# Table matmuls of two chunks spread over three groups of edges, sums added a group later, and a split moved to GpSimd

**Profiler page.** How to read it: one execution, slowest core, us unless ns; L and a number is a source line. 1 busy time by engine, 2 the same in 40 slices (tenths; PEclk the granted TensorE clock), 3 DMA queues, 4 the chain that set the end, 5 groups by cost and what they waited for, 6 DMA issues and landing times.

```text
span 2168.4 us, 75739 instructions
## 1 busy us (share of the span) xinstructions
PE 1986.2 (92%) x27174; PEld 1505.9 (69%) x27174; DVE 1348.9 (62%) x2807; ACT 785.7 (36%) x1451; POOL 1339.7 (62%) x1416
## 2 busy tenths in 40 slices
PE   2799999999999999999999999999999999999997
PEld 2577777676777677777767777777677776777776
DVE  7666566566656665665665666656666566666564
ACT  6343333333333333333333333333333333333321
POOL 7566666666666665666666666666666566666641
PEclk8588888898888888988888888889888888898875
DMA  7333333333333333333333333333333233333311
GB/s 188 69 75 76 67 66 79 70 68 69 74 70 67 69 79 65 70 76 72 68 68 72 73 68 68 77 68 69 76 71 70 63 75 75 67 69 74 70 37 30
DMA packets 233286, 155.88 MB, mean 72 GB/s; under 512 B 147545, under 2 KB 211277, under 8 KB 233083
## 3 DMA queue, kind: packets, MB, share of 16 engines
q1 hardware_dynamic: 162520, 76.34, 15.0%
q0 software_dynamic: 44640, 22.94, 10.1%
q10 hardware_dynamic: 26096, 56.21, 8.7%
HBM read 148.45 MB, written 6.78 MB: 72 GB/s over the span
## 4 chain that ended last, share of the span: by engine, by line
PE 85%; DVE 7%; issue 4%; DVEq 2%; DMA 1%; SPq 1%; ACT 0%; ACTq 0%
PE ps L867 38%; PE ps L842 16%; PE ps L849 10%; PE ps L827 8%; DVE q L1101 5%; PE ps L855 5%; PE ps L850 3%; PE ps L829 3%; DVEq L1106 1%; PE ps L918 1%; DVE f_x L1068 1%; DMA xr<-in_x 1%; DVE acc L1119 1%; ACT q L634 0%; DMA q_table<-q 0%
## 5 line engine op out<-in xcount | busy, mean ns | idle before, releaser
L550 POOL DMA_INDIRECT f_x<-in_x,f_src x1395 | 1328.5, 952 | 765.4 <-issue 399.0
L867 PE MATMUL ps<-qf,qr 125*128 125x320 bf16 x3360 | 793.4, 332 | 0.0
L1101 DVE TENSOR_TENSOR q<-ps,f_sa 128x1008 f32<-128x1008 f32 x522 | 606.0, 1203 | 8.1
L867 PE MATMUL ps<-qr 125*128 125x320 bf16 x1680 | 552.8, 329 | 0.0
L842 PE MATMUL ps<-q,f_x 128*32 128x84 f32 (+1 forms) x12528 | 390.3, 262 | 128.2 <-DVE q L1101 117.9
L867 PEld LDWEIGHTS ps<-qf,qr 125*128 125x128 bf16 x3360 | 346.5, 107 | 168.2
L842 PEld LDWEIGHTS ps<-q,f_x 128*32 128x32 f32 x12528 | 300.7, 118 | 202.8 <-DVE q L1101 132.0
L680 ACT COPY f_z<-ps 128x315 f32<-128x315 f32 x522 | 196.2, 430 | 534.5 <-PE ps L842 534.5
L1119 DVE TENSOR_TENSOR acc<-acc,ps 32x128 f32 x261 | 73.4, 281 | 431.3 <-PE ps L855 431.3
L849 PEld LDWEIGHTS ps<-wz,f_z 128*126 128x126 f32 x2088 | 297.8, 221 | 62.4 <-ACT f_z L680 33.0
L849 PE MATMUL ps<-wz,f_z 128*126 128x32 f32 x2088 | 327.8, 305 | 0.0
(11 more groups left out here) (125 smaller groups left out, 1036.5 us busy)
## 6 DMA issues: line engine op xcount, KB each, us to landing
q<-source_places ACTq DMA_DIRECT2D x168, 320.0 KB
f_rows<-edge_relation SPq DMA_DIRECT2D x261, 144.0 KB
f_rhs<-q_table SPq DMA_DIRECT2D x1560, 9.2 KB
f_x<-in_x,f_src POOLq DMA_INDIRECT x1395
f_rows<-edge_window_row SPq DMA_DIRECT2D x261, 48.0 KB
f_src<-in_src_cols SPq DMA_DIRECT2D x256, 3.0 KB, 1.9
q_table<-q SPq DMA_DIRECT2D x5, 643.1 KB
out<-qr SPq DMA_DIRECT2D x5, 280.0 KB
```

What stands on the lines that cost most here:

```text
L550: return nc.gpsimd.indirect_dma_start(into, None, table, bass.IndirectOffsetOnAxis(ap=index, axis=0))
L867: last = nc.tensor.matmul(table_ps[o % HOTS], f_hot[:, o % HOTS, t * P:(t + 1) * P], x3[a][:, t * HW:(t + 1) * HW], start=(t == 0 and a == ...
L1101: nc.vector.tensor_tensor(f_w[:, k % 2, chunks, 1:NB + 1, :], vq_ps[k % 2][:, chunks, 0:NB].rearrange("p c (b o) -> p c b o", o=1).broadca ...
```

**Starting point.**

- time, median of 3 runs: 2170.03 us (2167.55 to 2170.35)
- profiled execution, its own time: 2170.6 us
- its span: 2168.4 us
- mean granted clock of TensorE: 0.839
- PE (matmuls) busy: 1986.2 us, 92%
- DVE busy: 1348.9 us, 62%
- POOL busy: 1339.7 us, 62%
- ACT busy: 785.7 us, 36%
- chain that ended last: PE 85%, DVE 7%, issue 4%
- DMA, mean: 72 GB/s

**Computes.**

```python
x_src, y = h[src], h[dst]
c = w_comp[etype]                                    # 16 coefficients per edge
xb = jnp.einsum('ei,bio->ebo', x_src, weight)
msg = jnp.einsum('eb,ebo->eo', c, xb)
x_hat = x_src @ A1_w.T + A1_b
y_hat = y @ A2_w.T + A2_b + rel_emb[etype]
a = tanh(relu(sum(x_hat * y_hat, -1) / sqrt(32)))
nei = segment_sum(a[:, None] * msg, dst, num_segments=N)
last_e = segment_max(arange(E), dst, num_segments=N)
curr = h[src[last_e]] @ self_loop_weight
h_new = relu(where(in_deg > 0, nei + curr, 0))
out = layernorm(x + h_new)
```

**Change tried.** In `TAKEN` groups (k % 3 is 0 or 1) the table of a chunk was summed in one piece, three groups ahead. Now groups k % 3 = 0, 1, 2 each do 20 matmuls: the last 20 of the table of k + 4, the first 20 of that of k + 5, and the last 10 of that of k + 4 with the first 10 of that of k + 5. The one-hots are made five groups ahead, and their rows are loaded a group before that. VectorE adds the sums of g - 4 instead of g - 3, and does `last_weights` and `pick` before the wait for tanh. TensorE places before it looks up. The subtractions that split x into three parts are done by GpSimd ahead of its loop, and ScalarE's first copies of the split come earlier.

```diff
-    LEAD = 3
+    LEAD = 5
+    CYCLE = 3
...
             with pool.Else():
+                def leave_x(n, part):
+                    cols = slice(n * NT * D // SPIECE, (n + 1) * NT * D // SPIECE)
+                    pool.wait_ge(x_split, SPIECE * part + n + 1)
+                    nc.gpsimd.tensor_tensor(x_rest[n], xr[:, cols] if part == 0 else x_rest[n], x3[part][:, cols], ALU.subtract).then_inc(x_left, 1)
+
+                pool.wait_ge(tables, TABLES * 16)
+                for part in range(2):
+                    for n in range(SPIECE):
+                        leave_x(n, part)
...
-                if o + VR < NTAKEN:
-                    load_places(turns, o + VR)
-                elif not end:
-                    load_places(turns + 1, o % VR)
...
+                        if taken(i, k + LEAD + 1, peel, end) is not None:
+                            load_places(i + (k + LEAD + 1) // SLOTS, ORDER[(k + LEAD + 1) % SLOTS])
                         if taken(i, k + LEAD, peel, end) is not None:
                             hot(i, k + LEAD, peel, end)
...
-            def table_sum(i, k, peel):
+            def table_sum(i, k, peel, first, end):
                 m = taken(i, k, peel, False)
                 o = ORDER[k % SLOTS]
-                pe.wait_ge(hot_ready, m + 1)
...
-                if not (peel and o < HOTS):
-                    pe.wait_ge(picked, m - HOTS + 1)
-                for t in range(HT):
-                    for a in range(3):
-                        last = nc.tensor.matmul(table_ps[o % HOTS], f_hot[:, o % HOTS, t * P:(t + 1) * P], x3[a][:, t * HW:(t + 1) * HW],
-                                                start=(t == 0 and a == 0), stop=(t == HT - 1 and a == 2))
-                last.then_inc(table_summed, 1)
+                if first == 0:
+                    pe.wait_ge(hot_ready, m + 1)
...
+                    if not (peel and o < HOTS):
+                        pe.wait_ge(picked, m - HOTS + 1)
+                for n in range(first, end):
+                    t, a = n // 3, n % 3
+                    last = nc.tensor.matmul(table_ps[o % HOTS], f_hot[:, o % HOTS, t * P:(t + 1) * P], x3[a][:, t * HW:(t + 1) * HW],
+                                            start=(n == 0), stop=(n == 3 * HT - 1))
+                if end == 3 * HT:
+                    last.then_inc(table_summed, 1)
...
                         scatter(g, k, peel and k < 2)
+                        if not (peel and k < 2):
+                            place(g - 2, k - 2)
                         if not (end and k >= groups - 2):
                             lookup(g + 2, k + 2, row_use(i, k + 2))
-                        if not (peel and k < 2):
-                            place(g - 2, k - 2)
                         if not (peel and k < 1):
                             weigh(g - 1, k - 1)
-                        if taken(i, k + LEAD, peel, end) is not None:
-                            table_sum(i, k + LEAD, peel)
+                        for ahead, first, stop in (((LEAD - 1, HT, 3 * HT),), ((LEAD, 0, 2 * HT),), ((LEAD - 1, 2 * HT, 3 * HT), (LEAD, 0, HT)))[k % CYCLE]:
+                            if taken(i, k + ahead, peel, end) is not None:
+                                table_sum(i, k + ahead, peel, first, stop)
...
+                        last_weights(g, k, peel and k < 2)
                         if not (peel and k < 2):
                             places(g - 2, k - 2, peel and k < 4)
-                        weights(g, k, peel and k < 2)
                         if coming:
                             pick(i, k + 1, peel)
-                        if not (peel and k < 3):
-                            add_h(g - 3, k - 3, base, peel and k == 3)
+                        weights(g, k)
+                        if not (peel and k < 4):
+                            add_h(g - 4, k - 4, base, peel and k == 4)
                         if coming:
                             choose(i, k + 1, peel)
-                        if peel:
-                            for n in range(SPIECE if k < 2 else 0):
-                                leave_x(n, k)
                         spread(g, k)
```

More of the change, by code:

```diff
@@ L126, in build @@
     assert SLOTS % RS == 0 and SLOTS % 2 == 0 and 0 < LASTC <= FC and PLACES <= P and KL <= P and R < QP and QW_ROWS >= WIN and N == NPART * NT == GC * NT and E == GC * GN and N % ZB == 0 and NT % QB == 0 and NT % HB == 0
-    assert QROW <= P and SLOTS % 2 == 0 and HSPAN == 2 * NPART * TB and SLOTS <= ENDG <= 2 * SLOTS and NTAKEN % VR == 0 and NTAKEN % HOTS == 0
+    assert QROW <= P and SLOTS % 2 == 0 and HSPAN == 2 * NPART * TB and SLOTS <= ENDG <= 2 * SLOTS and NTAKEN % VR == 0 and NTAKEN % HOTS == 0 and SLOTS % CYCLE == 0 and all(k % CYCLE < 2 for k in TAKEN) and 3 * NTAKEN == 2 * SLOTS
     assert HCOL + GWIN <= 512 and HWCOL + D <= 512 and HW <= 512
@@ L646, in _, with split_x @@
                     cast_q(n - 2, 2)
+            def split_x(n, part):
+                cols = slice(n * NT * D // SPIECE, (n + 1) * NT * D // SPIECE)
+                if part > 0:
+                    act.wait_ge(x_left, SPIECE * (part - 1) + n + 1)
+                nc.scalar.copy(x3[part][:, cols], xr[:, cols] if part == 0 else x_rest[n]).then_inc(x_split, 1)
+            for n in range(SPIECE):
+                split_x(n, 0)
             for n in range(-(-CPP // LBANK)):
@@ L702, in hot @@
                 act.wait_ge(hot_rows[o % VR], (turns - 1) * (16 * uses) + 16 * (o // VR) + 16)
+                if peel and o == 0:
+                    act.wait_ge(x_split, 3 * SPIECE)
                 if not (peel and o < HOTS):
@@ L729, in _ @@
             with act.Else():
-                for o in range(VR):
-                    load_places(1, o)
                 for n in range(SPIECE):
-                    split_x(n, 0)
+                    split_x(n, 1)
                 def turn(i, groups, peel, end):
@@ L742, in turn @@
                             copy_h(g - 2, k - 2, peel and k == 2)
+                        if taken(i, k + LEAD + 1, peel, end) is not None:
+                            load_places(i + (k + LEAD + 1) // SLOTS, ORDER[(k + LEAD + 1) % SLOTS])
                         if taken(i, k + LEAD, peel, end) is not None:
                             hot(i, k + LEAD, peel, end)
-                        if peel and k < 2:
+                        if peel and k == 0:
                             for n in range(SPIECE):
-                                split_x(n, k + 1)
+                                split_x(n, 2)
                 turn(0, SLOTS, True, False)
@@ L855, in place @@
                 nc.tensor.matmul(h_ps[k % 2], f_h[:], f_pl[:, k % 2, :], start=True, stop=True).then_inc(placed, 1)
-            def table_sum(i, k, peel):
+            def table_sum(i, k, peel, first, end):
                 m = taken(i, k, peel, False)
                 o = ORDER[k % SLOTS]
-                pe.wait_ge(hot_ready, m + 1)
-                if peel and o == 0:
-                    pe.wait_ge(x_split, 3 * SPIECE)
-                if not (peel and o < HOTS):
-                    pe.wait_ge(picked, m - HOTS + 1)
-                for t in range(HT):
-                    for a in range(3):
-                        last = nc.tensor.matmul(table_ps[o % HOTS], f_hot[:, o % HOTS, t * P:(t + 1) * P], x3[a][:, t * HW:(t + 1) * HW],
-                                                start=(t == 0 and a == 0), stop=(t == HT - 1 and a == 2))
-                last.then_inc(table_summed, 1)
+                if first == 0:
+                    pe.wait_ge(hot_ready, m + 1)
+                    if peel and o == 0:
+                        pe.wait_ge(x_split, 3 * SPIECE)
+                    if not (peel and o < HOTS):
[6 more added lines that the diff above has]
+                    last.then_inc(table_summed, 1)
             with pe.If(general > 0):
@@ L1068, in choose @@
                 nc.vector.tensor_reduce(f_x[:, k % SLOTS, FC - 1, 0:D], f_sel[:].rearrange("p h d -> p d h"), AX_X, ALU.add).then_inc(chosen, 1)
[L1070 to L1073, removed]
             def score(g, k, use, use_ahead, chunks, m):
@@ L1085, in score, with last_weights @@
                 nc.vector.tensor_reduce(f_sc[:, k % 2, :], f_prod[:], AX_X, ALU.add).then_inc(score_ready, 1)
-            def weights(g, k, first):
+            def last_weights(g, k, first):
                 if not first:
@@ L1091, in weights @@
                 nc.vector.tensor_tensor(f_w[:, k % 2, :, 0, :], s_ps[k % 2], f_last[:, bass.ds(g * FC, FC)].rearrange("p (c o) -> p c o", o=1).broadcast_to([P, FC, WIN]), ALU.mult)
+            def weights(g, k):
                 dve.wait_ge(tanh_ready, g + 1)
@@ L1168, in turn @@
                         ahead = None if end and k >= groups - 2 else row_use(i, k + 2)
-                        if not (peel and k < 3):
-                            base = window_base(g - 3)
+                        if not (peel and k < 4):
+                            base = window_base(g - 4)
```

(12 more changed lines are left out.)

**Estimate beforehand.** It took GpSimd's gathers (6.57 us a group) to bound the kernel, nearly meeting TensorE's 6.46 us; with 0.1 us added, 98 + 261 x 6.67 = 1839 us, range 1800 to 1910 us.

**Effect.** The edit saved 15.6% of the run time.

The kernel with the change takes 1830.05 us (median of 4 runs, 1826.9 to 1834.95) against 2168.79 us (4 runs): ratio 0.8443, 95% interval 0.8418 to 0.8468, some 339 us less.

The account below looks back on a forecast made before the run.

Parts of the forecast that it names:

- The time goes to what GpSimd's gathers allow: Main loop: after TensorE's 6.46 us a group, the next bound is GpSimd's gathers, 19.7 us a cycle, 6.57 us a group.
- 6.57 us a group for the gathers, 0.1 us for friction: Main loop: 16 gathers a cycle at 1.23 us each, plus about 0.1 us for friction and clock falls: 6.67 us a group.
- 98 us for start and end, and 261 groups: Whole kernel: before, 261 groups at 7.93 us take 2070 us, leaving 98 us for start and end.
- TensorE needs 6.46 us a group at full clock: TensorE in the loop: 3 x 3.67 + 2 x 4.18 = 19.4 us a cycle, if gap and low clock go.
- the 3.67 us of work other than the table: TensorE, each group: time at full clock for everything but the table's matmuls, read from the kernel before.
- The even spread keeps the group without a table from ending in a gap: TensorE in the loop: every group gets 20 of 60 table matmuls; the 1.12 us gap was expected to go.
- The split of x costs nothing: Before the loop's first gather: the split moves from VectorE to GpSimd, which only waits then; nothing counted for it.
- TensorE waits a little in every group and the clock never stays high: Slower case, main loop: waits for gathers, everything some 1.6 times as long, 10.3 us a group, about 2790 us; slower 0.03.

**Why the prediction was right.**

**The main cause.** In the kernel before, VectorE could spread the weights of the next group only after it had added a sum that TensorE placed in the current group. In the group without a table, TensorE had nothing left to do meanwhile: a gap of 1.12 us, in each cycle of three groups. VectorE around the gap, in the kernel before (the add, then the spread that the scatter at 1017.62 us waited for):

```profile
1015.33 0.28 DVE L1119 TENSOR_TENSOR acc<-acc,ps 32x128 f32 x1 [1.76 <-PE ps L855]
1015.64 0.69 DVE L1068 TENSOR_REDUCE f_x<-f_sel 128x32 f32<-128x320 f32 x1
1016.36 2.32 DVE L1101 TENSOR_TENSOR q<-ps,f_sa 128x1008 f32<-128x1008 f32 x2
```

Behind the gap the granted clock fell from 1.00 to 0.50, and the next group with its table took 11.36 us instead of 7.85 us (0.39 us of that is a second wait for the spread). The change takes this away twice. With the adds of one group later and the place before the lookup alone, the kernel took 1822.79 us; with the even spread (and the split on GpSimd) but neither of these, 1832.6 us; with everything, 1830.05 us; before, 2168.79 us. What brought the 339 us is thus the end of the gap and of the low clock behind it, and either way of closing it is enough. The low clock weighs more than the gap itself: from 200 to 1600 us TensorE ran 400 us at 0.50 before and 58 us after; over the span its busy time fell by 282.2 us for the same matmuls, its idle time by 53.1 us. Not all of the 282.2 us is the clock's: with the even spread and TensorE's old order, the same matmuls took 1737.6 us, 248.6 us less than before; the last 33.6 us come with the new order.

The traces before and after, in stretches of 2 us around such a gap and in the first part of the loop after. Kernel before (us, PE busy with count, granted clock, DMA share, GB/s):

```profile
1016.00:1018.00 2.00, 0.88 (x23) 1.00 0.54 114
1018.00:1020.00 2.00, 1.61 (x55) 0.84 0.51 87
...
1022.00:1024.00 2.00, 2.00 (x9) 0.50 0.47 105
1024.00:1026.00 2.00, 2.00 (x9) 0.50 0.24 35
1026.00:1028.00 2.00, 2.00 (x16) 0.95 0.77 171
```

Kernel after, longer stretches (us, busy of PE, PEld, DVE, ACT and POOL, granted clock, DMA share, GB/s):

```profile
120.00:200.00 80.00, 80.00 (x1350) 63.32 (x1349) 64.31 (x134) 38.10 (x71) 60.52 (x64) 1.00 0.41 94
200.00:500.00 300.00, 297.42 (x4896) 232.31 (x4895) 231.98 (x486) 132.75 (x251) 226.84 (x241) 0.99 0.40 87
500.00:1000.00 500.00, 482.11 (x7796) 372.16 (x7795) 373.93 (x775) 206.92 (x400) 378.35 (x400) 0.98 0.40 84
```

The falling clock is like what the Trainium skill describes, page "TensorE: Matmul & The Clock Gate", section "HAM oscillation — how this bites in real kernels": a loop whose waits between bursts of matmuls throw the clock back in each round. Here it was so in each cycle, 59 falls in 1400 us, but behind far shorter waits: those of the page's example last about 3 to 5 us, the gap here 1.12 us. For a single core, the section "What's actually happening" of the same page of the Trainium skill knows two levels of the clock; the traces agree, with 1.00 and 0.50 in all stretches but those that hold a change.

**"The time goes to what GpSimd's gathers allow."** Right. A gather costs 1.25 us and three groups have 16, so 20.0 us, 6.67 us a group. In the kernel after, GpSimd waited 2.1 us for scatters in 1400 us, and VectorE 155.5 us for gathered rows. With one gather in each group left out, the changed kernel took 1720.3 us, 110 us less.

**"6.57 us a group for the gathers, 0.1 us for friction."** The sum of 6.67 us was right, its terms weren't, so its exactness is luck. The prediction divided an issue time of 346.5 us over all 1208 gathers of 1800 us, though the profile had put it down to only 1057 of them; the other 151 are listed as waits for TensorE, and their own 0.30 us is most likely inside those waits. The gather's price is 1.25 us, not 1.23, and 16 of them are 20.0 us, which is 6.67 us a group with nothing for friction.

**"98 us for start and end, and 261 groups."** Here too two errors nearly cancel. The profiled execution of the changed kernel took 75.7 us up to the loop's first gather, 1706.3 us from there to the last one, and 51.1 us behind it. So 127 us lie outside, not 98, and inside are 1359 gathers and not 1395, since 36 were done before the loop: 1706 us where the prediction had 1741.

**"TensorE needs 6.46 us a group at full clock."** Too high: 6.19 us, read from groups of the changed kernel that start 6.19 us apart, and again with gathers left out. The term that was too large is the 3.67 us of work other than the table: it was read from the kernel before, where TensorE places behind the lookup, and the change puts the place first. That is worth 0.30 us a group, which the prediction left out. With the even spread and the old order the groups started 6.49 us apart, which is the prediction's 6.46 us; with the new order 6.19 us. With the adds and the new order alone, a group with a whole table took 7.55 us instead of 7.85 us. So the two bounds were not nearly equal, as the prediction said: GpSimd's lies 0.48 us a group above TensorE's. This is also why an occasional fall of the clock costs little: TensorE has time to catch up with the gathers. The changed kernel had 17 falls in 1400 us, and GpSimd waited only 2.1 us for it.

**"The even spread keeps the group without a table from ending in a gap."** True, but not needed for this time. The prediction named both parts without asking whether one was enough. With the gathers as the bound, the spread adds nothing to the adds and the order (1830.05 us against 1822.79 us). With a gather fewer in each group it shows: 1720.3 us for the whole change, 1775.06 us for adds and order alone. And with whole tables in an otherwise changed kernel the time was 1906.59 us, since the clock fell behind pauses of only 0.46 to 0.49 us. Why it fell there behind 29 of 67 such pauses in 1400 us, and behind only 3 of 56 pauses of 0.35 to 0.46 us in the kernel with adds and order alone (its seven other falls stand at pauses of 0.93 to 1.71 us), is open.

**"The split of x costs nothing."** This step was wrong: the split cost about 6.5 us at the loop's first gather. GpSimd had nothing else to do there, but VectorE did not get on meanwhile. While GpSimd did its four subtractions (the first and the last are shown), two compares of VectorE took 12.69 us together, 12.36 us of it the first one, which ended 0.2 us behind the last subtraction:

```profile
55.56 3.22 POOL L578 TENSOR_TENSOR qr<-xr,qf 125x1600 f32<-125x1600 f32 x1
55.95 12.69 DVE L1069 TENSOR_SCALAR f_oh<-f_rows,iota_p 128x768 bf16<-128x768 bf16 x2 [2.87 <-issue]
65.07 3.01 POOL L578 TENSOR_TENSOR q<-q,qf 125x1600 f32<-125x1600 f32 x1
```

The same two compares in the kernel with the adds and the order alone, where the split stays with VectorE:

```profile
55.45 0.75 DVE L1055 TENSOR_SCALAR f_oh<-f_rows,iota_p 128x768 bf16<-128x768 bf16 x2 [1.70 <-DMA f_rhs<-q_table]
```

The compares took 12.66 to 13.58 us in all four kernels with the split on GpSimd, and 0.75 to 0.86 us in the three without it. TensorE's first lookup waits for them, and it started at 68.41 us instead of 55.97 us. The loop's first gather came at 75.67 us instead of 69.11 us; in the first groups behind it GpSimd waited for scatters twice more (0.79 and 4.20 us), and its last gather came at 1782.01 us instead of 1769.68 us. Both kernels took 51 us from there, so nearly all of the 12.4 us between their profiled executions arose in the first groups. In the medians it is 7.3 us (1830.05 us against 1822.79 us). With the even spread and TensorE's old order the split is on GpSimd too, and there the first gather came at 75.86 us and the last at 1775.43 us. The split was not tried alone: its delay is read from these traces, not measured as a time of its own.

**"TensorE waits a little in every group and the clock never stays high", the way to a slower kernel of about 2790 us.** It didn't come about: in the changed kernel TensorE does wait because of the gathers, 38.7 us in 50 waits of up to 1.9 us from 200 to 1600 us, but the mean clock there is 0.98.

**What to carry to other kernels.**

When TensorE does almost all the work and its clock falls in each round, look for the pause in front of the fall and price both: here 1.12 us of waiting cost 3.5 us more in the group behind it. Follow the pause back to a result that another engine consumes one round too early, and try that small shift before a new distribution of the work. Then look at the next bound before adding more: the gathers hid all that the even spread was worth. To price an engine's operation, take starts of adjacent operations in a stretch without waits, not sums of idle time divided by counts, and ask whether the change itself alters what was read. When work moves to an idle engine, look at what the others do at that moment: here a compare of 0.41 us on VectorE lasted over 12 us while GpSimd subtracted.

**What the runs showed of the hardware.**

- A short pause can be enough for the clock: in the changed kernel with whole tables, all 29 falls to 0.50 in 1400 us came behind pauses of 0.46 to 0.49 us, and the time at 0.50 was about 10 us a fall (290 us over 29 falls). In the kernel before it was about 6.8 us (400 us over 59 falls), with pauses of 1.12 us or 1.12 and 0.39 us.
- The same pause isn't always followed by a fall. In the kernel with whole tables 38 of 67 had none behind them, those at 1017.98 and 1036.97 us among them. With adds and order alone, three falls came behind 56 pauses of 0.35 to 0.46 us; with one gather fewer in each group as well, five behind 73.
- From 200 to 1600 us the indirect gathers kept their price of 1.25 us (0.95 us and 0.30 us of issue) in every kernel, while the core's DMA traffic went from 71 GB/s in the kernel before to 85 GB/s in the changed one.
- At the start of these kernels, GpSimd and VectorE took longer for some operations while the other worked beside them. While GpSimd did four subtractions of 125x1600 fp32 (12.5 us), one VectorE compare of 128x768 bf16 took 12.36 us, where its like takes 0.41 us. And with the subtractions on VectorE, gathers of GpSimd beside them took 1.80 and 1.43 us instead of 0.95 us (at 69.21 and 71.31 us of the kernel before).
